# The router product with token rows stationary and the split weights as 16 moving columns

## The edit

`route1` takes the tokens as the stationary side (128 tokens of `xt`, high or low part, for each of four chunks of features) and moves 16 columns past them: the 8 high and the 8 low parts of the router's weights, which now lie side by side. That is 4 x 4 x 2 = 32 matmuls, and the logits come with tokens on partitions, in two halves that VectorE adds, with the bias (now broadcast to all partitions). It includes the low-low product. ScalarE's pass over the logits, the four transposes and their use of a PSUM bank are gone.

```diff
-MISC = ("biasT", "shift", "vals", "denT", "denB", "norm2", "route1", "route2", "route3")
+MISC = ("biasT", "shift", "vals", "denT", "denB", "norm2", "route1", "route3")
...
-        brt = sb("brt", [NE, 1])
+        brt, lb = sb("brt", [P, NE]), sb("lb", [P, G, NE])
...
-        wrt_raw, wrt = sb("wrt_raw", [P, NC, NE]), sb("wrt", [P, 2, NC, NE], F32R)
+        wrt_raw, wrt = sb("wrt_raw", [P, NC, NE]), sb("wrt", [P, NC, 2, NE], F32R)
...
-        lt = qn[0:NE, :]
...
-                sp.dma_start(brt[:], bg.rearrange("(e a) -> e a", a=1)).then_inc(ld_small, 16)
+                sp.dma_start(brt[:], bg.rearrange("(a e) -> a e", a=1).to_broadcast((P, NE))).then_inc(ld_small, 16)
...
-                elif kind == "route1":
-                    n, b, _u = misc[piece]
-                    act.wait_ge(m_full, n + 1)
-                    nc.scalar.activation(lt, ps_m[b][0:NE, :], ACT.Identity, bias=brt[:]).then_inc(m_free[b], 1)
...
-                    link(v.tensor_copy(wrt[:, 0], wrt_raw[:]))
-                    v.tensor_tensor(wrt[:, 1], wrt_raw[:], wrt[:, 0].bitcast(F32), ALU.subtract)
+                    link(v.tensor_copy(wrt[:, :, 0, :], wrt_raw[:]))
+                    v.tensor_tensor(wrt[:, :, 1, :], wrt_raw[:], wrt[:, :, 0, :].bitcast(F32), ALU.subtract)
...
                 elif kind == "route2":
-                    n, b, u = misc[piece]
+                    n, b, u = misc[("route1",)]
                     dve.wait_ge(m_full, n + 1)
-                    v.tensor_copy(lg[:], ps_m[b][:, 0:G * NE].rearrange("p (t e) -> p t e", t=G)).then_inc(m_free[b], 1)
+                    parts = ps_m[b][:, 0:G * 2 * NE].rearrange("p (t a e) -> p t a e", t=G, a=2)
+                    link(v.tensor_tensor(lb[:], parts[:, :, 1, :], brt[:].unsqueeze(1).to_broadcast((P, G, NE)), ALU.add))
+                    v.tensor_tensor(lg[:], parts[:, :, 0, :], lb[:], ALU.add).then_inc(m_free[b], 1)
...
                 elif kind == "route1":
                     to = m_bank(piece)
                     pe.wait_ge(derived, 1)
-                    up(to[0:NE, :], lambda a, k: wrt[:, a, k, :], slice(0, TOK)).then_inc(m_full, 1)
-                elif kind == "route2":
-                    to = m_bank(piece)
-                    _n, b, u = misc[("route1",)]
-                    pe.wait_ge(m_free[b], u + 1)
                     for t in range(G):
-                        ins = nc.tensor.transpose(to[:, t * NE:(t + 1) * NE], lt[:, t * P:(t + 1) * P], ident[0:NE, 0:NE])
+                        for k in range(NC):
+                            for a in range(2):
+                                ins = mm(to[:, t * 2 * NE:(t + 1) * 2 * NE], xt[:, a, k, t * P:(t + 1) * P],
+                                         wrt[:, k].rearrange("p a e -> p (a e)"), start=k + a == 0, stop=k + a == NC)
                     ins.then_inc(m_full, 1)
```

## The computation

```python
def _L0_ffn_ref(x, Wg, bg, Wgate, bgate, Wup, bup, Wdown, bdown, Ws_up, bs_up, Ws_down, bs_down):
    xf = x.reshape(T, d)
    gate = xf @ Wg + bg                                   # router: 512 -> 8 logits
    vals, ids = jax.lax.top_k(gate, n)                    # n = 6 routed experts
    masked = jnp.full_like(gate, -jnp.inf).at[rows, ids].set(vals)
    probs = jax.nn.softmax(masked, axis=-1)
    w = probs[:, :n] * routed_mask
    g = jnp.einsum('td,ndh->tnh', xf, Wgate) + bgate
    u = jnp.einsum('td,ndh->tnh', xf, Wup) + bup
    h = jax.nn.silu(g) * u
    eo = jnp.einsum('tnh,nhd->tnd', h, Wdown) + bdown
    routed_out = jnp.einsum('tnd,tn->td', eo, w)
    share = jax.nn.silu(xf @ Ws_up + bs_up) @ Ws_down + bs_down
    return (routed_out + share).reshape(b, s, d)
x = x + jnp.tanh(g_xattn[0]) * _L0_xattn_ref(_layernorm(x), ctx, ctx)
x = x + jnp.tanh(g_ffn[0]) * _L0_ffn_ref(_layernorm(x), ...)
```

## Where the time went without the edit

| | |
|---|---|
| median of 3 runs | 230.9 us (230.88 to 232.03) |
| profiled execution | 231.67 us; span of its slowest core 229.8 us |
| TensorE matmul busy | 218.5 us, 95% of the span |
| TensorE weight loads busy | 150.6 us, 66% |
| VectorE / ScalarE / GpSimd busy | 110.6 / 115.1 / 141.3 us |

### One profiled run, no edit

The page is one execution under the profiler, slowest core; times in us unless marked ns, Lnnn a source line. Parts: engine busy times, 40 slices in busy tenths (PEclk is TensorE's granted clock), DMA queues, the critical chain, the costliest instruction groups (busy, mean ns, idle before and its releaser), DMA issues. The chain is left out here.

```text
span 229.8 us, 3461 instructions; the slowest of 8 cores (227.3 to 229.8 us)
## 1 busy us (share of the span) xinstructions
PE 218.5 (95%) x1212; PEld 150.6 (66%) x1212; DVE 110.6 (48%) x205; ACT 115.1 (50%) x200; POOL 141.3 (61%) x134
## 2 busy tenths in 40 slices
PE   7979999988999999999998999999999999999994
PEld 2436445352554462596976888888888888888882
DVE  3677856583659541382594294044134134224404
ACT  4797887791879994644461352243243333333100
POOL 4376985874668999333549478664665765765120
PEclk9985999997999999999999999999999999999999
DMA  7369644433433700899993000000000000000004
GB/s 132 103 149 223 157 119 80 105 82 94 103 93 81 250 3 3 260 282 299 287 316 110 1 3 0 0 0 3 0 0 0 0 3 0 0 0 1 3 0 183
DMA packets 15577, 20.28 MB, mean 88 GB/s; under 512 B 2684, under 2 KB 8856, under 8 KB 15560
## 3 DMA queue, kind: packets, MB, share of 16 engines
q1 hardware_dynamic: 15560, 20.06, 31.7%
HBM read 13.68 MB, written 1.05 MB: 64 GB/s over the span
## 5 line engine op out<-in xcount | busy, mean ns | idle before, releaser
L710 DVE TENSOR_REDUCE negmax<-ps_s 128x1 fp32r<-128x512 f32 x64 | 42.2, 687 | 23.4 <-PE ps_s L881 23.0
L514 POOL TENSOR_TENSOR arena<-probs,arena 128x512 fp32r<-128x512 f32 x30 | 39.2, 1312 | 15.2 <-ACT arena L638 15.2
L638 ACT ACTIVATE arena<-probs 128x512 fp32r<-128x512 f32 x30 | 18.9, 632 | 54.4 <-PE ps_t L823 19.8
L600 ACT ACTIVATE probs<-ps_t 128x512 f32<-128x512 f32 x64 | 36.4, 596 | 14.0 <-PE ps_t L902 13.4
L519 POOL TENSOR_TENSOR arena<-hv,arena 128x512 fp32r<-128x512 f32 x16 | 21.0, 1311 | 25.6 <-DVE arena L808 25.6
L881 PE MATMUL ps_s<-arena 96*128 96x512 f32 x64 | 30.9, 485 | 3.3 <-DVE negmax L710 1.4
L902 PE MATMUL ps_t<-arena 97*128 97x512 f32 x64 | 28.0, 442 | 1.5 <-ACT arena L592 1.1
L492 POOL TENSOR_TENSOR sdn_raw<-probs 128x512 f32<-128x512 f32 x16 | 20.5, 1278 | 9.6 <-PE ps_d L927 5.5
L881 PEld LDWEIGHTS ps_s<-arena 96*128 96x128 f32 x64 | 12.7, 200 | 19.0 <-DVE negmax L710 8.5
L821 PE MATMUL ps_t<-xt,arena 128*128 128x512 f32 (+1 forms) x64 | 23.5, 367 | 0.5 <-ACT hv L657 0.5
L821 PE MATMUL ps_s<-xt,arena 128*128 128x512 f32 (+1 forms) x64 | 23.4, 366 | 0.1
(11 more groups left out here) (165 smaller groups left out, 409.3 us busy)
## 6 DMA issues: line engine op xcount, KB each, us to landing
arena<-arena SPq DMA_DIRECT2D x81, 64.0 KB, 2.0
probs<-in_L_ffn_Wgate SPq DMA_DIRECT2D x5, 512.0 KB, 10.3
probs<-in_L_ffn_Wup SPq DMA_DIRECT2D x5, 512.0 KB, 10.5
probs<-in_L_ffn_Wdown SPq DMA_DIRECT2D x5, 512.0 KB, 11.3
xa<-in_x SPq DMA_DIRECT2D x4, 256.0 KB, 3.5
ct<-in_ctx SPq DMA_DIRECT2D x4, 256.0 KB, 4.3
sup_raw<-in_L_ffn_Ws_up SPq DMA_DIRECT2D x1, 1024.0 KB, 9.3
sdn_raw<-in_L_ffn_Ws_down SPq DMA_DIRECT2D x1, 1024.0 KB, 10.7
```

The lines of the kernel that those rows point to most:

```text
L514: gp.tensor_tensor(shaped(w_slot(u)[:, 1, :], src), src, shaped(w_slot(u)[:, 0, :], src).bitcast(F32), ALU.subtract).then_inc(wlo_rdy, 1)
L600: nc.scalar.activation(probs[:, g % 2, h % HG, c, :], ps_t[c % 2][:], ACT.Exp).then_inc(t_free, 1)
L638: nc.scalar.activation(shaped(w_slot(u)[:, 0, :], src), src, ACT.Copy).then_inc(whi_rdy, 1)
L710: v.tensor_reduce(negmax[:, h % 2, c:c + 1], ps_s[c % 2][:], axis=AX.X, op=ALU.max, negate=True)\
```

## Expected

TensorE was taken to set the pace where the change acts. Adding 0.9 us for the block, 0 for the transposes and 0 to 0.2 for VectorE, 230.9 becomes 231.9 us, 8 times in 10 between 230.4 and 232.8.

## On the chip

New time over old: 1.0089, so slower.

The change takes 233.15 us (median of 7, 232.83 to 233.88); beside it the kernel before took 231.73 us (median of 7, 230.16 to 255.42). In some executions, whatever the kernel, the cores of one die run at a lower clock and take longer, as the 255.42 us; ratios and means leave these out. Without it the kernel before averaged 231.3 us and the change 233.3 us. The ratio is 1.0089, 95% interval 1.0065 to 1.0114: slower by 0.9%, some 2.1 us. The profiled execution took 232.83 us, its slowest core (core 2) 231.0 us.

The account below looks back on a forecast made before the run.

Parts of the forecast that it names:

- the sum of the priced terms: Whole kernel: +0.9 us on the router block, 0 for the transposes, 0 to 0.2 us for VectorE.
- The router block (the 32 pairs) becomes bound by its loads: TensorE's router product: 32 load-and-matmul pairs at 0.115 us each take 3.7 us, 0.9 us more than before (0.4 to 1.2).
- The four transposes bring nothing: TensorE after the router: removing 0.41 us of transposes only lengthens its wait for ScalarE's shared-expert output; gain 0.
- VectorE's extra operation adds 0 to 0.2 us: VectorE's copy of the logits (0.18 us) becomes two operations, adding up to 0.2 us to the chain TensorE awaits.
- The rest of the kernel moves along: Everything outside the priced terms shifts with the block, with no further cost or gain.
- strongest way to the other side: Router block: pairs at 0.068 us or so take 2.2 us, transposes' 0.41 us is gained; about 229.9 us; faster 0.07.

## Afterwards

### Why the prediction was wrong

The forecast was 231.9 us from 230.9, a loss of 0.4%, with 232.8 us as the upper end; the change took 233.15 us, 0.9% slower than the kernel before beside it (ratio 1.0089, 1.0065 to 1.0114). The direction and the sum of the priced terms held; a cost that the sum did not have was as large as all of it. Of the 1.4 us between the forecast and the mean of the change, 233.3 us, some 0.4 us is the start of the sum: the kernel before averaged 231.3 us beside the change, not 230.9.

- **The router block (the 32 pairs) becomes bound by its loads, and costs 0.9 us more (0.4 to 1.2): right, a little high.** It took 3.50 us in place of 2.79, so 0.71 more, at 0.109 us for each pair of a 128-column load and a 16-column matmul; the estimate was 0.115. With 128 moving columns in place of 16 the block took 3.53 us, and with half of the loads 1.71 us: the loads set the time, and the columns don't. The Trainium skill's "TensorE: Matmul & The Clock Gate", section "LDWEIGHTS (loading the stationary operand)", puts a load at its columns divided by 1.2 in ns, 107 ns for 128. The step of a pair agrees (0.109 us); the row of a single load shows more, 0.192 us.
- **The four transposes bring nothing: right.** TensorE's next wait for ScalarE's shared-expert output grew from 0.46 to 0.99 us, by 0.53 us: the 0.41 us of the transposes and 0.11 us by which the chain behind the wait grew. That chain begins behind the router block and does not see the transposes.
- **VectorE's extra operation adds 0 to 0.2 us: the size held, but by luck.** From the end of the block to the matmul that ends the wait it is 8.30 us in place of 8.19. Yet 0.10 of these 0.11 us lie ahead of VectorE's work on the logits, which begins 4.71 us after the block in place of 4.61; the first matmul behind the narrow pairs alone gives 0.08 us, as the next one starts 0.20 us after it in place of 0.12. The extra operation delayed the next one by 0.22 us, and VectorE's routing difference soon behind it took 0.84 us in place of 1.06, which gave this back. Why it got shorter stays open.
- **The rest of the kernel moves along: wrong, and this is the step that failed.** It takes for granted that TensorE keeps its full clock. On cores where it does, the way from the start of the block to the end of the kernel grew from 124.8 to 125.6 us, 0.8 us, within the priced sum. But on 9 of the 16 cores in two profiles of the change, the granted clock fell for some microseconds in or right behind the block (on one core to 0.50 of full speed for 6 us), and 256-column matmuls stepped at 0.21 us in place of 0.12. There the same way took 125.9 to 127.2 us, up to 2.4 us more than before. The kernel's time is that of its slowest core, and with such a loss on half of the cores the slowest comes later: its span averaged 231.5 us over all executions of the change, 230.3 us where the pairs had 128 columns and kept the clock, and 229.4 us in the kernel before. In a single execution that need not be a core with a fall behind the block; in the first profile it was a core that had lost its time earlier, in the first stage.

So of the 2.1 us lost, 0.8 to 1 us is the longer way at full clock, which was forecast, and about 1 us is the clock, which was not. The main cause of the loss beyond the forecast is thus the clock, and it is the narrowness of the matmuls that brings it down: with the same loads, the same bias and the same VectorE work, but 128 columns moved past each load in place of 16, no core of eight lost its clock in the profile, the granted clock over the whole span averaged 0.982 in 12 executions, as in the kernel before, where the change had 0.975 in 15, and the ratio was 1.0047 (1.0018 to 1.0076). The narrow form had 1.0089 in both of its comparisons (1.0065 to 1.0114 and 1.0055 to 1.0123). The difference, 0.0042 of 231 us, is about 1.0 us, and the slowest core's span says much the same (231.5 in place of 230.3 us). The intervals of the ratios overlap, so the size is less sure than the cores' clocks. The other direction agrees: with the narrow block added to the kernel before, six of eight cores lost their clock, the way to the end grew by 3.47 us on the two that kept it and by 4.9 to 6.6 us on the six, and the kernel took 1.0218 of the time (1.0168 to 1.0268), 5.0 us. The copy of the bias to 128 partitions, the other suspect, is cleared: added to the kernel before it gave 1.0005 (0.9979 to 1.0031).

The forecast's "strongest way to the other side" supposed narrow pairs at 0.068 us or so, a step that none of its rows shows; the pairs took 0.109 us.

What stays open: which cores lose the clock, and when within the block, differed between executions of the same kernel, and no run here settles it. With half of the pairs (1.71 us) none of the six cores that could be read lost it, in one profile.

### What to carry to other kernels

To turn a product round so that the wide operand is stationary trades moving columns for loads: price the pair by its load (here 0.109 us for 128 columns of float32r), which a 16-column matmul can't hide (here 32 pairs took 3.50 us, 0.71 us more than the twelve 512-column matmuls that they replaced). Then ask what the array does meanwhile: 3.5 us of such pairs took the clock away from the well-filled matmuls behind them on 9 of 16 cores, and moving 128 columns past each load, even useless ones, cost 0.03 us and kept it on all 8. A gain on an engine that is about to wait (here the transposes) is worth only what the wait leaves of it, so follow the chain that ends the wait back to its start before booking it.

### What the runs showed of the hardware

A busy row did not keep TensorE's clock. On one core of the change the granted clock averaged 0.57 over 5 us in which both its matmul and its load rows were busy 5.00 us; the block in which this stretch begins differed from the 128-column form, whose eight cores kept their clock, only in how many columns passed each load. At the lower level the granted clock was 0.50, 1.2 in place of 2.4 GHz; 512-column matmuls stepped at 0.43 us in place of 0.23, and 256-column ones at 0.21 in place of 0.12. The Trainium skill's "TensorE: Matmul & The Clock Gate", "Part 1: The HAM clock gate", names these two levels, set by how busy the array has been, and calls the lower one idle. On the levels the traces agree. If idle is read as a gap between instructions they differ, since by its rows the engine had none here, and the measurement decides.
